# One exp over two score buffers, and a later reciprocal copy, in an attention and feed-forward kernel

### Which function is being tuned?

```python
q = jnp.einsum('bsm,hmd->bhsd', x, kernel[0])   # k, v likewise with kernel[1], kernel[2]
scores = jnp.einsum('bhsd,bhtd->bhst', q, k) * (1.0 / (d * d * h))
attn = jax.nn.softmax(scores, axis=-1)
out = jnp.einsum('bhst,bhtd->bhsd', attn, v)
out = jnp.einsum('bsf,fm->bsm', out_heads_joined, WO[0])
x = layernorm(x + out)
x_prev = x shifted by one token
xr = mu_r * x + (1 - mu_r) * x_prev
xk = mu_k * x + (1 - mu_k) * x_prev
r = jax.nn.sigmoid(xr @ W_r.T)
x = layernorm(x + r * (jnp.square(jax.nn.relu(xk @ W_k.T)) @ W_v.T))
```

### What does the change do?

The two score buffers become one tensor SAB of 2,048 columns, halves used in turn. Within a tile the first and the last step have their own exp over 1,024 columns; all others are paired, and one exp at the second step of the pair reads both halves and writes both PB slots. At a head pair's end, the copy to RSB and the multiply into ABA are emitted after the spreading matmul, in place of right behind the reciprocal. For tiles after the first of a sequence, the later fillers start at step 50 and 100 in place of 44 and 96.

```diff
--- before.py
+++ after.py
@@ -153,8 +153,7 @@
         CSTB = sbt("cstb", [128, 32], BF16)
         MUS = sbt("musb", [128, 18], F32)
 
-        SA = pst("psa", [128, 1024])
-        SB2 = pst("psb", [128, 1024])
+        SAB = pst("psab", [128, 2048])
         PV = pst("pspv", [128, 512])
         DEN = pst("psden", [128, 512])
         G0 = pst("psg0", [128, 512])
@@ -779,7 +778,7 @@
 
                 def emit_scores_exp(hp, kt):
                     g = gkt[0]
-                    sps = SA if (g % 2 == 0) else SB2
+                    so = (g % 2) * 1024
                     if kt == 0 and qev.get(hp):
                         wait("t", c_vg, qev[hp])
                     if g - 2 in exp_hist:
@@ -788,15 +787,29 @@
                     qb = QTB[64:128, hp * QT:(hp + 1) * QT]
                     ka = KTB[0:64, hp * S + kt * 128: hp * S + (kt + 1) * 128]
                     kb = KTB[64:128, hp * S + kt * 128: hp * S + (kt + 1) * 128]
-                    mm(sps[:, 0:512], ka, qa, True, True, tp=(0, 0))
-                    nsc = mm(sps[:, 512:1024], kb, qb, True, True, tp=(64, 0),
-                             inc=c_sc)
-                    pbs = PB[:, (g % PBS) * 1024:(g % PBS) * 1024 + 1024]
-                    wait("a", c_sc, nsc)
-                    if g - PBS >= 0:
-                        wait("a", c_kt, g - PBS + 1)
-                    npp = act(pbs, sps[:, 0:1024], AF.Exp, scale=SCALE, inc=c_p)
-                    exp_hist[g] = npp
+                    mm(SAB[:, so:so + 512], ka, qa, True, True, tp=(0, 0))
+                    nsc = mm(SAB[:, so + 512:so + 1024], kb, qb, True, True,
+                             tp=(64, 0), inc=c_sc)
+                    loc = g % (NHP * NKT)
+                    if loc == 0 or loc == NHP * NKT - 1:
+                        pbs = PB[:, (g % PBS) * 1024:(g % PBS) * 1024 + 1024]
+                        wait("a", c_sc, nsc)
+                        if g - PBS >= 0:
+                            wait("a", c_kt, g - PBS + 1)
+                        npp = act(pbs, SAB[:, so:so + 1024], AF.Exp,
+                                  scale=SCALE, inc=c_p)
+                        exp_hist[g] = npp
+                    elif loc % 2 == 0:
+                        s0 = ((g - 1) % PBS) * 1024
+                        s1 = (g % PBS) * 1024
+                        wait("a", c_sc, nsc)
+                        if g - PBS >= 0:
+                            wait("a", c_kt, g - PBS + 1)
+                        npp = act(
+                            bass.AP(PB, s1,
+                                    [[PBS * 1024, 128], [s0 - s1, 2], [1, 1024]]),
+                            SAB[:, 0:2048], AF.Exp, scale=SCALE, inc=c_p)
+                        exp_hist[g - 1] = exp_hist[g] = npp
                     gkt[0] += 1
                     return g
 
@@ -808,12 +821,20 @@
                        kt_ == 0, kt_ == NKT - 1, tp=(0, 32), inc=c_kt)
 
                 def emit_epi():
-                    nrc, nrb_res, b = att["epi"]
+                    nrc, nrb_res, b, hp_ = att["epi"]
                     att["epi"] = None
                     wait("t", c_rc, nrc)
                     nrb = mm(b.ap[:, :], CSTF[0:64, 256:384], RCR[0:64, :],
                              True, True, inc=c_rb)
                     assert nrb == nrb_res
+                    wait("a", c_rb, nrb_res)
+                    ncp = act(RSB[:, :], b.ap[:, :], AF.Copy, inc=c_ar)
+                    b.free = (c_ar, ncp)
+                    wait("v", c_ar, ncp)
+                    nao = vop("tensor_tensor",
+                              (ABA[:, hp_ * QT:(hp_ + 1) * QT], PV[:, :],
+                               RSB[:, :], ALU.mult), inc=c_ao)
+                    bPV.free = (c_ao, nao)
 
                 def emit_pv(hp_, kt_, g_):
                     wait("t", c_p, exp_hist[g_])
@@ -864,16 +885,8 @@
                         b = next_bank()
                         nrb_res = c_rb.n + 1
                         last_nrb[0] = nrb_res
-                        att["epi"] = (nrc, nrb_res, b)
+                        att["epi"] = (nrc, nrb_res, b, hp)
                         att["epi_cd"] = 1
-                        wait("a", c_rb, nrb_res)
-                        ncp = act(RSB[:, :], b.ap[:, :], AF.Copy, inc=c_ar)
-                        b.free = (c_ar, ncp)
-                        wait("v", c_ar, ncp)
-                        nao = vop("tensor_tensor",
-                                  (ABA[:, hp * QT:(hp + 1) * QT], PV[:, :],
-                                   RSB[:, :], ALU.mult), inc=c_ao)
-                        bPV.free = (c_ao, nao)
 
                 for hp in range(NHP):
                     for kt in range(NKT):
@@ -941,8 +954,8 @@
                         for i, op in enumerate(range(0, 8, 2)):
                             fillers.append((21 + 4 * i, mk_ap(op)))
                             fillers.append((23 + 4 * i, mk_mx(op)))
-                        steps = [44 + 3 * i for i in range(17)]
-                        steps += [96 + 2 * i for i in range(5)]
+                        steps = [50 + 3 * i for i in range(17)]
+                        steps += [100 + 2 * i for i in range(5)]
                     else:
                         steps = [24 + 3 * i for i in range(17)]
                         steps += [75 + 2 * i for i in range(5)]
```

### What did one profiled run look like?

One profiled execution on the slowest core, in us unless ns is written; L12 is line 12 of the kernel. 1 busy time (PEld: TensorE's weight loads), 2 busy tenths in 40 slices (PEclk: granted clock), 3 DMA queues, 4 the chain that ended last, 5 costly groups with the idle time before them and its releaser, 6 DMA issues.

```text
span 2795.6 us, 29976 instructions; the slowest of 8 cores (2780.4 to 2795.6 us)
## 1 busy us (share of the span) xinstructions
PE 2101.8 (75%) x10056; PEld 713.7 (26%) x10176; DVE 834.9 (30%) x1369; ACT 1244.9 (45%) x1441; POOL 20.2 (1%) x27
## 2 busy tenths in 40 slices
PE   0027888788878887888667978887888798878835
PEld 0013322222222232222223322222322232223212
DVE  0002300240424043404262205032324232423265
ACT  0000077466546644665300365646464645464601
POOL 0000000000000000000000000000000000000000
PEclk9998998899988898999878999888989898889868
DMA  9971300000320032002312103100130013001201
GB/s 172 206 180 30 90 1 1 31 1 31 90 76 1 31 83 83 1 31 79 87 16 30 61 31 105 32 31 1 61 106 31 1 62 105 31 1 61 91 30 60
DMA packets 85135, 157.23 MB, mean 56 GB/s; under 512 B 1984, under 2 KB 16384, under 8 KB 84992
## 3 DMA queue, kind: packets, MB, share of 16 engines
q1 hardware_dynamic: 61968, 123.84, 13.7%
q0 software_dynamic: 23024, 31.47, 7.5%
HBM read 155.31 MB, written 31.46 MB: 67 GB/s over the span
## 4 chain that ended last, share of the span: by engine, by line
PE 55%; ACT 17%; DVE 11%; DMA 9%; issue 7%; ACTq 1%; DVEq 0%; POOL 0%; SPq 0%; POOLq 0%
PE psg L99 27%; PE pspv L99 11%; PE psden L99 11%; ACT pb L109 10%; ACT lta L109 4%; PE psa L99 4%; DMA ws<-wts 3%; PE psb L99 3%; DMA wsc<-ws 2%; DVE xka L118 2%; DMA aba<-xT 2%; DVE stv L118 2%; DVE rg L118 2%; DVE recb L118 1%; DVE xra L118 1%
## 5 line engine op out<-in xcount | busy, mean ns | idle before, releaser
L109 ACT ACTIVATE pb<-psa 128x1024 bf16<-128x1024 f32 x512 | 522.9, 1021 | 434.0 <-PE psa L99 432.9
L109 ACT ACTIVATE pb<-psb 128x1024 bf16<-128x1024 f32 x512 | 523.8, 1023 | 378.2 <-PE psden L99 207.6
L99 PE MATMUL pspv<-pb,vtb 128*64 128x512 bf16 x2048 | 430.5, 429 | 22.7 <-DVE aba L118 22.6
L99 PE MATMUL psden<-pb,cstb 128*32 128x512 bf16 x2048 | 413.8, 413 | 0.0
L99 PE MATMUL psg<-aba,ws 128*128 128x512 bf16 x616 | 164.2, 422 | 245.1 <-DMA ws<-wsc 190.5
L99 PE MATMUL psg<-xra,ws 128*128 128x512 bf16 x1264 | 330.0, 410 | 11.8 <-issue 10.7
L99 PE MATMUL psa<-qtb,ktb 64*128 64x512 bf16 x1024 | 215.3, 407 | 153.2 <-ACT pb L109 93.0
L118 DVE TENSOR_TENSOR aba<-pspv,rsb 128x512 bf16<-128x512 f32 x64 | 44.3, 692 | 882.2 <-ACT rsb L109 881.2
L99 PE MATMUL psb<-qtb,ktb 64*128 64x512 bf16 x1024 | 205.9, 396 | 64.7 <-ACT pb L109 64.7
L99 PEld LDWEIGHTS pspv<-pb,vtb 128*64 128x64 bf16 x2048 | 110.5, 109 | 285.7 <-issue 285.7
L99 PEld LDWEIGHTS psg<-xra,ws 128*128 128x128 bf16 x1320 | 126.7, 104 | 198.4 <-issue 89.9
(11 more groups left out here) (100 smaller groups left out, 1567.8 us busy)
## 6 DMA issues: line engine op xcount, KB each, us to landing
ws<-wsc SPq DMA_DIRECT2D x36, 2048.0 KB, 8.9
ws<-wts POOLq DMA_DIRECT2D x8, 2048.0 KB, 25.5
y<-xT SPq DMA_DIRECT2D x8, 2048.0 KB, 10.7
outT<-outb SPq DMA_DIRECT2D x32, 512.0 KB, 3.6
wsc<-ws SPq DMA_DIRECT2D x7, 2048.0 KB, 15.2
aba<-xT POOLq DMA_DIRECT2D x8, 1024.0 KB, 8.5
xra<-xT POOLq DMA_DIRECT2D x6, 1024.0 KB, 10.2
cstf<-cst SPq DMA_DIRECT2D x1, 96.0 KB, 2.4
```

Source lines behind the costliest of these rows:

```text
L99: i = e.matmul(_o, _l, _r, start=_st, stop=_sp, tile_position=_tp, skip_group_check=True)
L109: i = e.activation(_o, _i, _f, scale=_s, bias=_b)
```

### How long did it take before?

| | us |
|---|---|
| time, median of 2 runs | 2801.42 (2800.62 to 2802.22) |
| profiled execution, its own time | 2797.45 |
| its span, slowest core | 2795.6 (8 cores: 2780.4 to 2795.6) |
| TensorE matmul busy | 2101.8 (75%) |
| ScalarE busy | 1244.9 (45%) |
| VectorE busy | 834.9 (30%) |
| chain that ended last: TensorE, ScalarE, VectorE | 55%, 17%, 11% |
| granted TensorE clock, mean of this core | 0.886 |

### What happened to the run time?

The kernel now needs 29.9% more time.

The kernel after takes 3,637.47 us (median of 11 runs) beside 2,801.96 us before: the ratio is 1.2993, with a 95% interval of 1.2945 to 1.304. That is about 836 us more, and the forecast of 3,330 us (3,180 to 3,560) had the direction right and the size too small.

The account below looks back on a forecast made before the run. TensorE and ScalarE were taken as equally loaded in the attention loop. To the time before, 497 us of pair waits less 50 and 10, plus about 90 of clock, gave 3,330 us, range 3,180 to 3,560.

Parts of the forecast that it names:

- the clock's term: Granted clock: an idle gap in each pair may make it fall to 0.50 more often; about 90 us added.
- 497 - 50 - 10 = 437 us of waiting: Attention loop: 371 pairs x 1.34 = 497 us, less some 50 already waited before and perhaps 10 from the moved copy.
- The wait per pair: Attention loop without other work: exp 1.87, TensorE work 1.30, signalling 0.1; about 3.3 us against 1.97, 1.34 more.
- the 50 and 10 us that the forecast took off: Some 50 us of TensorE waits behind exp already present; perhaps 10 us from the moved reciprocal copy at head-pair boundaries.
- 371 uncovered pairs: Attention tiles: 504 - 126 - 7 = 371 pairs have no projection behind exp to hide the wait.
- What the change saves: ScalarE: one start-up fewer per two steps; 1.87 us for 128x2048 against two exps of 1.02.
- The moved reciprocal copy: Head-pair boundary: lets ScalarE go on; perhaps 10 us, most of it off the path.
- The other side: Whole kernel: looser schedule keeps TensorE's clock at 1.0, fillers hide nearly all waits; 2,720 us; chance of faster 0.02.

### Why the direction was right and the size too small

**Main cause.** One exp over both score buffers ended the double buffering between TensorE and ScalarE. Before, ScalarE worked on one buffer while TensorE filled the other, and two steps took 1.97 us. After, TensorE may not write either buffer until the exp of both is done, and exp may not start until both are filled; two steps without other work take 3.55 us. On core 6 TensorE's wait for exp grew from 157.7 to 697.7 us. Two runs of identical instructions show the cause. With the wide exp cut into two and both buffers released at the end, the kernel took 3,695.6 us; with the first buffer released when its own exp ended, 3,133.4 us. With one exp per step and the copy at its old place again, the one tensor and the later fillers kept, it took 2,767.7 us.

**The second cause is the granted clock, and here the forecast failed.** The step that failed is the clock's term. The forecast added "about 90 us" for a clock that "may fall more often"; the runs put 221 to 336 us there. With five unread matmuls put into each of 341 gaps, the mean clock came back from about 0.76 to 0.89 and the kernel took 3,416 us in place of 3,637; by the ratios that is 221 us. This is a lower estimate, since the added work costs time where a gap was shorter than it. The upper estimate is the growth of TensorE's busy time on core 6, 2,438.3 - 2,101.8 = 336 us. The rows before showed 5 us at 0.50 after one stall at a head pair's end, and the forecast priced such episodes as rare. The gaps came in most pairs, and the clock stayed at 0.50 for tens of microseconds (0.50 in each of the four windows from 430 to 470 us).

The span of core 6 splits the miss. It grew by 830 us (2,795.6 to 3,625.8), of which 336 are busy time of TensorE and 494 are idle time. The forecast had 497 - 50 - 10 = 437 us of waiting and 90 us of clock. So the clock's term was short by 246 us and that of the waits by 57.

The Trainium skill's page "TensorE: Matmul & The Clock Gate", in "A second HAM failure mode: psum-queue depth-cycling", says that brief idling between groups of matmuls makes the clock swing between its two levels and costs throughput. This trace agrees: with gaps of 1.07 to 1.52 us per pair the clock went from 0.62 to 1.00 to 0.74 in the three windows of ten microseconds from 400 to 430 us, and its mean was about 0.76 against 0.89.

**The wait per pair was close, and too small.** The forecast had 3.3 us for a pair without other work; it is 3.55. Its own terms (1.87 + 1.30 + 0.1) make 3.27, which is 1.30 above 1.97 and not 1.34, or 482 us for its 371 pairs and not 497. The larger gap is elsewhere. The forecast put 1.30 us from the first scores to the exp plus 0.1 us of signalling. Measured are 0.14 us from the exp's end to the scores (412.12 to 412.26) and 1.53 us from there to the next exp (to 413.79), 1.67 in all: the last scores take 0.55 us from their start (413.24) until exp starts, and the forecast took the 0.32 us of spacing between matmuls. Over the 371 uncovered pairs of the forecast, 0.25 us more are 93 us. With them the waits come to 590, less the 50 and 10 us that the forecast took off: 530 us. The kernel with its gaps filled, at the old clock, still lost 0.2203 x 2,800 = 617 us, of which some is the filling itself.

**The count of uncovered pairs was about right, but the waits are of three kinds.** The forecast had 371 of 504 pairs uncovered, because a filler hides exp only where it follows it. TensorE waited 415 times for exp, against 153 before. By its timeline on core 0, 305 of these waits come straight behind the exp and make 378 us, 1.24 us each. Not foreseen was that other activations can stand in ScalarE's queue ahead of the pair's exp. The first kind is a sigmoid's three activations, where the filler came ahead of exp. ScalarE's timeline after, and the matmul that waited for it, show one case:

```profile
1200.52 0.60 ACT L109 ACTIVATE lta<-psg 128x512 f32<-128x512 f32 x1 [4.80 <-PE psg L99]
...
1201.20 0.72 ACT L109 ACTIVATE lta<-lta,musb 128x512 f32<-128x512 f32 x1
1202.02 0.63 ACT L109 ACTIVATE rg<-lta 128x512 bf16<-128x512 f32 x1
1202.55 1.86 ACT L109 ACTIVATE pb<-psab 128x2048 bf16<-128x2048 f32 x1
...
1204.56 0.61 PE L99 MATMUL psab<-qtb,ktb 64*128 64x512 bf16 x2 [3.27 <-ACT pb L109]
```

TensorE stood idle 3.27 us there, twice the usual gap. There are 49 waits of this kind, 2.54 us each, 125 us in all. The other kind is the end of a head pair, where the logarithm and the exponential that invert the denominators come first:

```profile
428.69 0.59 ACT L109 ACTIVATE lta<-psden 64x512 f32<-64x512 f32 x1 [2.08 <-PE psden L99]
429.37 0.63 ACT L109 ACTIVATE rcr<-lta 64x512 f32<-64x512 f32 x1
429.91 1.85 ACT L109 ACTIVATE pb<-psab 128x2048 bf16<-128x2048 f32 x1
431.91 0.61 PE L99 MATMUL psab<-qtb,ktb 64*128 64x512 bf16 x2 [2.88 <-ACT pb L109]
```

There are 56 of these, 3.21 us each, 180 us in all (the five waits left over make 9 us). No run takes either kind away by itself.

**What the change saves was rightly held for small, and was smaller.** The forecast estimated 0.17 us per pair from single activations of 597 and 1,021 ns. Two exps back to back take 1.94 us and the wide one 1.88: 0.06 us. The Trainium skill's page "Perfetto Trace Analysis", in "Optimizing Scalar/DVE Operations", says that grouping operations can improve throughput if the engine is saturated. ScalarE was busy only 45% of the span before, but in the stretches of the loop without fillers it was saturated, busy 1.97 of 1.97 us. So the condition held there, and still nothing was gained: TensorE was busy throughout as well, and 0.06 us saved stands against 1.58 us lost per pair.

**The moved reciprocal copy was forecast to give some 10 us.** No gain shows in the totals, and no run has it apart from the pairing. The waits show that its own price is small: value matmuls waited 27.0 us for the multiply before and 32.2 us after. The spreading matmul waited 58.2 us for the reciprocal before and 13.6 after, but the longer wait for exp at a head pair's end has taken that place.

**The other side.** The forecast's way to a faster kernel was that a looser schedule holds the clock at 1.0. The opposite happened: the gaps brought the clock down.

### What carries over to other kernels?

Before merging two instructions into one, look at what each releases: an instruction that reads both halves of a double buffer makes one buffer of them. Price that by writing the loop as a chain, with the measured time from a matmul's start to its consumer's start as the last link, not the spacing between matmuls. Where the new chain leaves TensorE a gap in every round, price the rest of its work at the lower clock, over the whole stretch and not for a few microseconds.

### What was not expected of the hardware?

- TensorE's clock stayed at 0.50 (1.2 GHz of 2.4) over windows in which TensorE was busy 7.86 of 10 us, with a gap of 1.07 us in each pair. The same loop with the gap cut to 0.32 us was granted 1.00. That is not the whole of it: with the first buffer released early, core 6 had 0.50 in every window from 370 to 440 us, though TensorE was busy 9.34 to 9.56 of 10 us in four of them. What brings the clock back is open.
- 1,705 matmuls whose results nobody reads, 454 us of busy time, made a kernel 221 us faster by the ratios.
- Half the clock lengthened a pair by a quarter only (4.44 against 3.55 us), since part of TensorE's longer work falls under the exp.
- One tensor for both score buffers and the feed-forward fillers from step 50 in place of 44, with single exps, gave 0.85% (ratio 0.9915; 2,767.7 against 2,795.2 us). TensorE's wait for exp fell from 157.7 to 146.5 us with it; what makes the rest, and which of the two it is, is open.
